# An embedding tower: seven features instead of five by one-hot products, and two PSUM banks taken in strict turns

## The edit

Features 22, 23, 24, 25 and 9, 15, 18 are now hot (six tables of 1000 rows and one of 1250, in chunks of 125 rows: 58 chunks instead of 40), and 19 features stay cold, in five groups. The two hot groups and five cold groups of a tile use the two PSUM banks strictly by turns, so the owner of a group alternates from tile to tile. Each table is loaded by two DMAs, of 112 and 13 partitions, in place of one of 125, into a staging place that overlaps the buffers of the dot products, and the product waits table by table. The one-hot matrix is made group by group, in shares placed after each cold group. Layer 1's chunks follow cold groups 0, 1, 2, 3 rather than 0, 1, 3, 5.

```diff
-    SHARES = ((0, 2), (2, 3), (3, CH))
-    LAYER1_AFTER = (0, 1, 3, 5)
+    LAYER1_AFTER = (0, 1, 2, 3)
+HOT_GROUPS = ((22, 23, 24, 25), (9, 15, 18))
+COLD_GROUPS = ((1, 2, 3, 4), (5, 6, 7, 8), (10, 11, 12, 13), (14, 19, 20, 21), (16, 17, 26))
+    def bank_and_turn(u, k, t, kind, i):
+        if kind == "cold":
+            special = {0: (0, 1, 3, 5, 6)[i], 1: EACH + NH + i, TILES - 1: NH + EACH * (TILES - 1) + i}
+            c = EACH * u + NH + NH + i
+        else:
+            special = {0: (2, 4)[i], 1: EACH + i, 2: EACH + NH + NC + i}
+            c = EACH * u - EACH + NH + i
+        if isinstance(t, int) and t in special:
+            return special[t] % 2, special[t] // 2
+        return c % 2, EACH * k + c // 2
...
-                sp.dma_start(table_of(table, s).rearrange("k (c d) -> k c d", c=CH),
-                             io[f"tbl_{f - 1}"].rearrange("(c k) d -> k c d", k=K)).then_inc(table_loaded[s], 16)
+                for k0, k1 in ((0, 112), (112, K)):
+                    sp.dma_start(staged[s][k0:k1].rearrange("k (c d) -> k c d", d=D), rows_by_chunk[k0:k1]) \
+                      .then_inc(table_loaded[s], 16)
...
+            SHARES = ((0, 0, 3), (0, 3, 6), (0, 6, ends_of[0]), (1, 0, 4), (1, 4, ends_of[1]))
...
+                for i in range(NC):
+                    empty_cold(copy, dve, 0, u, k, t, i)
+                    if i == NC - 1:
+                        next_rows(u, k, t)
+                    g, c0, c1 = SHARES[i]
...
+                        make_onehot(g, u, k + 1, t + 2, c0, c1)
...
             def tile0(u, k, t):
-                for i in range(len(groups)):
-                    transposes(0, 0, 0, i)
-                pe.wait_ge(split[2], HOT)
-                for b in (1, 0):
-                    onehot_products(b, 0, 0)
+                transposes(0, 0, 0, 0)
+                transposes(0, 0, 0, 1)
+                onehot_products(0, 0, 0, 0)
+                transposes(0, 0, 0, 2)
+                onehot_products(0, 0, 0, 1)
+                transposes(0, 0, 0, 3)
+                transposes(0, 0, 0, 4)
+                gram_wait(0, 0, 0)
...
-                for i in range(len(groups)):
+                for i in range(NC):
                     transposes(u, k, t, i)
                     for c in range(C1):
                         if behind and (LAYER1_AFTER if there(t + 1) else LAYER1_AFTER_LAST)[c] == i:
                             last = layer1_chunk(u, t - 2, c, h1p[:, c * P:(c + 1) * P])
```

More of the change, by code:

```diff
@@ L29 @@
 P = 128
-def hot_features(table_rows):
-    return [1 + i for i, n in enumerate(table_rows) if n == 1000][-5:]
+HOT_GROUPS = ((22, 23, 24, 25), (9, 15, 18))
+COLD_GROUPS = ((1, 2, 3, 4), (5, 6, 7, 8), (10, 11, 12, 13), (14, 19, 20, 21), (16, 17, 26))
+K = 125
 def build(nc, io):
@@ L51, in build @@
     assert TILES % 2 == 0 and TILES >= 6 and D == P
[L55 to L84, removed]
+    rows_of = {f: io[f"tbl_{f - 1}"].shape[0] for group in HOT_GROUPS for f in group}
+    chunks_of = {f: -(-n // K) for f, n in rows_of.items()}
@@ new lines, in build @@
+    assert all(n % K == 0 and n <= 1250 for n in rows_of.values())
+    hot = [f for group in HOT_GROUPS for f in group]
+    cold = [f for group in COLD_GROUPS for f in group]
+    assert sorted(hot + cold) == list(range(1, NF))
+    HOT, NH, NC = len(hot), len(HOT_GROUPS), len(COLD_GROUPS)
+    CH = min(chunks_of.values())
+    CHMAX = max(chunks_of.values())
+    ends_of = [max(chunks_of[f] for f in group) for group in HOT_GROUPS]
+    table_at, columns = {}, 0
+    for f in hot:
+        table_at[f] = columns
+        columns += chunks_of[f] * D
@@ new lines, in build, with long_ones, onehot_at, onehot_columns @@
+    TABLE = columns
+    row_at = {f: i for i, f in enumerate(cold)}
+    def long_ones(g):
+        return [s for s, f in enumerate(HOT_GROUPS[g]) if chunks_of[f] > CH]
+    def onehot_at(g, s, c):
+        if c < CH:
+            return (c * len(HOT_GROUPS[g]) + s) * P
+        extra = long_ones(g)
+        return (CH * len(HOT_GROUPS[g]) + (c - CH) * len(extra) + extra.index(s)) * P
+    def onehot_columns(g):
+        return (CH * len(HOT_GROUPS[g]) + (ends_of[g] - CH) * len(long_ones(g))) * P
@@ L90, in build, with of_tile @@
+    def of_tile(t, u, k):
+        return 1 - u, k + u, t + 1
     pieces, c, row = [], 0, 0
@@ L135, in build @@
         idx = [sb(f"idx{u}", [P, FIELDS], i32) for u in range(2)]
-        rows = [sb(f"rows{u}", [P, NF * D]) for u in range(2)]
+        rows = [sb(f"rows{u}", [P, len(cold) * D]) for u in range(2)]
         dense = sb("dense", [P, TILES * P])
         ident = sb("ident", [P, P])
[L139 to L145, removed]
+        stage = sb("stage", [P, CHMAX * D])
+        parts = [sb(f"table_part{i}", [K, TABLE], bf16) for i in range(3)]
+        row_of = sb("row_of", [P, CHMAX], i32)
+        row_of16 = sb("row_of16", [K, CHMAX * P], fp16)
+        hot_ids = [sb(f"hot_ids{u}", [P, HOT * P], i32) for u in range(2)]
+        hot_ids16 = [sb(f"hot_ids16_{u}", [K, HOT * P], fp16) for u in range(2)]
+        onehot = [sb(f"onehot{g}", [K, onehot_columns(g)], bf16) for g in range(NH)]
         feats = [sb(f"feats{u}", [P, P * PAD]) for u in range(2)]
-        dots = [sb(f"dots{u}", [PAD, (NF - 1) * P]) for u in range(2)]
+        dots = [sb(f"dots{u}", [P, (NF - 1) * P]) for u in range(2)]
         z = [sb(f"z{u}", [P, ZC * P]) for u in range(2)]
@@ L172, in build @@
         table_loaded = [sem(f"table_loaded{s}") for s in range(HOT)]
+        split = [sem(f"split{i}") for i in range(3)]
+        split_rest = sem("split_rest")
         weights_loaded = sem("weights_loaded")
@@ L246, in table_of @@
         def table_of(tensor, s):
-            return tensor[:, s * CH * D:(s + 1) * CH * D]
+            return tensor[:, table_at[hot[s]]:table_at[hot[s]] + chunks_of[hot[s]] * D]
+        staged, room = [], [(d, (NF - 1) * P) for d in dots] + [(stage, CHMAX * D)]
+        for f in hot:
+            n = chunks_of[f] * D
+            home = next(i for i, (_, left) in enumerate(room) if left >= n)
+            tensor, left = room[home]
+            staged.append(tensor[0:K, left - n:left])
+            room[home] = tensor, left - n
         def last_h1p(c):
@@ L303, in gather @@
                 pool.wait_ge(idx_staged, t + 1).then_inc(tiles_begun, 1)
-                for i, group in enumerate(groups):
+                for i, group in enumerate(COLD_GROUPS):
                     for f in group:
                         pool.indirect_dma_start(
-                            rows[u][:, f * D:(f + 1) * D], None, io[f"tbl_{f - 1}"][:, :],
+                            rows[u][:, row_at[f] * D:(row_at[f] + 1) * D], None, io[f"tbl_{f - 1}"][:, :],
                             bass.IndirectOffsetOnAxis(idx[u][:, f - 1:f], 0)).then_inc(gathered[u][i], 16)
-            pool.iota(row_of[:, :], [[K, CH]], base=0, channel_multiplier=1).then_inc(row_of_ready, 1)
+            pool.iota(row_of[:, :], [[K, CHMAX]], base=0, channel_multiplier=1).then_inc(row_of_ready, 1)
             pool.memset(ident[:, :], 0.0).then_inc(ident_ready, 1)
@@ L337, in copy_features, with empty_cold, empty_hot @@
             return last
[L339 to L348, removed]
+        def empty_cold(copy, eng, own, u, k, t, i):
+            b, turn = bank_and_turn(u, k, t, "cold", i)
+            if b == own:
+                eng.wait_ge(tp_ready[b], turn + 1)
+                copy_features(copy, u, b, COLD_GROUPS[i]).then_inc(tp_copied[b], 1)
+        def empty_hot(copy, eng, own, u, k, t, g):
+            b, turn = bank_and_turn(u, k, t, "hot", g)
+            if b == own:
+                eng.wait_ge(tp_ready[b], turn + 1)
+                copy_features(copy, u, b, HOT_GROUPS[g]).then_inc(tp_copied[b], 1)
         @block.vector
@@ L355, in stage_rows, with make_onehot @@
                 copy(idx[u][:, :], ids[:, bass.ds(t * FIELDS, FIELDS)]).then_inc(idx_staged, 1)
-            def make_onehot(u, t, first, last):
+            def make_onehot(g, u, k, t, first, last):
+                at = sum(len(group) for group in HOT_GROUPS[:g]) * P
+                width = len(HOT_GROUPS[g])
                 if first == 0:
                     dve.wait_ge(hot_ids16_ready, t + 1)
+                    if not isinstance(t, int) or t > 0:
+                        b, turn = bank_and_turn(1 - u, k - 1 + u, t - 1, "hot", g)
+                        dve.wait_ge(tp_ready[b], turn + 1)
                 for c in range(first, last):
-                    made = dve.tensor_tensor(
[L364 to L371, removed]
+                    here = range(width) if c < CH else long_ones(g)
+                    lo, n = here[0], len(here)
+                    assert list(here) == list(range(lo, lo + n))
+                    to = onehot_at(g, lo, c)
+                    row = row_of16[:, c * P:(c + 1) * P].rearrange("k (s b) -> k s b", s=1)
+                    made = dve.tensor_tensor(
```

(198 more changed lines are left out.)

21 lines of the change are left out of this document (9 added, 12 removed).

## The program it belongs to

```python
e = jnp.stack([tbl_0[ids[:, 0]], ..., tbl_25[ids[:, 25]]], axis=1)      # (2048, 26, 128)
# tables: one of 125000 rows, eight of 12500, eleven of 1250, six of 1000; 128 floats a row
sd = jnp.einsum('bfd,bd->bf', e, dense)
ss = jnp.einsum('bfd,bgd->bfg', e, e)
iu, ju = jnp.triu_indices(26, k=1)
z = jnp.concatenate([dense, sd, ss[:, iu, ju]], axis=1)
h = jnp.concatenate([z, dense], axis=1)                                   # (2048, 607)
h = jnp.maximum(h @ W_top1 + b_top1, 0.0)                                 # 512
h = jnp.maximum(h @ W_top2 + b_top2, 0.0)                                 # 256
y = h @ W_top3                                                            # 1
```

## The kernel as it stood

| | before |
|---|---|
| time, median of 3 (lowest, highest) | 462.15 us (461.85, 463.97) |
| profiled execution, span | 460.1 us |
| GpSimd (POOL) busy | 331.1 us, 72% |
| TensorE matmuls (PE) busy | 372.8 us, 81% |
| VectorE (DVE) busy | 212.3 us, 46% |
| ScalarE (ACT) busy | 186.2 us, 40% |
| chain that ended last | POOL 57%, issue 22%, PE 8%, SP queue 5%, DMA 4%, DVE 3% |

### Its profile

How to read it: one execution, slowest core, us unless ns; L and a number is a source line. 1 busy time by engine, 2 the same in 40 slices (tenths; PEclk the granted TensorE clock), 3 DMA queues, 4 the chain that set the end, 5 groups by cost and what they waited for, 6 DMA issues and landing times.

```text
span 460.1 us, 10211 instructions
## 1 busy us (share of the span) xinstructions
PE 372.8 (81%) x4082; PEld 360.3 (78%) x4082; DVE 212.3 (46%) x440; ACT 186.2 (40%) x329; POOL 331.1 (72%) x347
## 2 busy tenths in 40 slices
PE   0100798889999999999796979989698987979597
PEld 0100598889999999999795979989597987969496
DVE  5142455266463737373634535373453734325152
ACT  1033334245444444544352533444244533435241
POOL 6777777787777777777777777777777777777510
PEclk9999999999999999999998997999799998989889
DMA  3477323232323232324232332423223232222200
GB/s 102 149 219 210 94 75 95 54 82 62 91 60 90 58 91 57 93 55 94 53 91 57 69 78 55 96 54 93 55 64 84 56 92 56 66 56 60 56 7 12
DMA packets 28648, 36.09 MB, mean 78 GB/s; under 512 B 8914, under 2 KB 20520, under 8 KB 28503
## 3 DMA queue, kind: packets, MB, share of 16 engines
q0 software_dynamic: 10880, 22.08, 20.4%
q1 hardware_dynamic: 15931, 9.29, 7.1%
q10 hardware_dynamic: 1820, 4.48, 2.8%
HBM read 32.73 MB, written 0.01 MB: 71 GB/s over the span
## 4 chain that ended last, share of the span: by engine, by line
POOL 57%; issue 22%; PE 8%; SPq 5%; DMA 4%; DVE 3%; ACT 0%; POOLq 0%
POOL rows L306 57%; DMA table<-in_tbl 4%; SPq L274 4%; PE gp L613 3%; PE tp L586 1%; DVE feats L336 1%; SPq L277 1%; PE tp L597 1%; PE h2p L635 1%; PE gp L736 1%; PE h1p L625 1%; DMA rows<-in_tbl,idx 1%; DVE table_part L419 1%; DVE table L414 0%; ACT table_part L490 0%
## 5 line engine op out<-in xcount | busy, mean ns | idle before, releaser
L306 POOL DMA_INDIRECT rows<-in_tbl,idx x336 | 328.0, 976 | 104.2 <-issue 101.8
L613 PE MATMUL gp<-feats 128*123 128x104 f32 x1024 | 123.8, 279 | 2.8 <-ACT feats L490 1.6
L613 PEld LDWEIGHTS gp<-feats 128*123 128x123 f32 x1024 | 119.9, 196 | 4.0 <-issue 3.1
L336 DVE COPY feats<-tp 128x256 f32<-128x256 f32 (+2 forms) x80 | 49.7, 654 | 156.2 <-PE tp L586 84.1
L597 PE MATMUL tp<-ident,rows 128*128 128x128 f32 x336 | 57.3, 293 | 78.1 <-DMA rows<-in_tbl,idx 47.3
L490 ACT ACTIVATE feats<-tp 128x512 f32<-128x512 f32 (+2 forms) x96 | 64.7, 741 | 138.0 <-PE tp L597 81.3
L586 PE MATMUL tp<-onehot,table_part 125*128 125x128 bf16 x1920 | 112.2, 221 | 3.4 <-DVE onehot L363 2.8
L586 PEld LDWEIGHTS tp<-onehot,table_part 125*128 125x128 bf16 x1920 | 110.8, 99 | 4.0 <-issue 2.3
L490 ACT ACTIVATE dots<-gp 27x208 f32<-27x208 f32 x128 | 78.7, 615 | 75.2 <-PE gp L613 74.5
L597 PEld LDWEIGHTS tp<-ident,rows 128*128 128x128 f32 x336 | 39.6, 148 | 88.3 <-issue 66.4
L327 DVE COPY dots<-gp 27x208 f32<-27x208 f32 x128 | 76.8, 600 | 43.4 <-PE gp L613 42.4
(11 more groups left out here) (35 smaller groups left out, 69.4 us busy)
## 6 DMA issues: line engine op xcount, KB each, us to landing
rows<-in_tbl,idx POOLq DMA_INDIRECT x336
hot_ids<-in_hot_ids ACTq DMA_DIRECT2D x14, 312.5 KB
table<-in_tbl SPq DMA_DIRECT2D x5, 500.0 KB
dense<-in_dense_by_tile SPq DMA_DIRECT2D x1, 1024.0 KB, 7.8
hot_ids<-in_hot_ids SPq DMA_DIRECT2D x2, 312.5 KB
z<-dots SPq DMA_DIRECT2D x16, 39.0 KB
w<-in_W_top SPq DMA_DIRECT2D x1, 512.0 KB
z<-dots SPq DMA_DIRECT2D x16, 30.0 KB
```

What stands on the lines that cost most here:

```text
L306: pool.indirect_dma_start(rows[u][:, f * D:(f + 1) * D], None, io[f"tbl_{f - 1}"][:, :], bass.IndirectOffsetOnAxis(idx[u][:, f - 1:f], 0)) ...
L336: last = copy(dst[:, f:f + (n - 1) * step + 1:step, :], src[:, at:at + n, :])
L613: last = pe.matmul(gp[h % 2][0:P - PAD + NF, c * P:c * P + PER * (NF - 1)], feats[u][:, b * PAD:(b + PER - 1) * PAD + NF], batch[:, b:b + ...
```

## Timing with the edit

Run time went up by 2.7%.

The kernel after takes 475.17 us (median; 473.86 to 477.16) against 462.71 us before: a ratio of 1.027, 95% interval 1.024 to 1.030. It is slower, by 12.5 us.

The account below looks back on a forecast made before the run. GpSimd's gathers bound the kernel before, TensorE the one after: tile 2's gram products near 96 us, then 13 tiles of 26.4 us less 11 us reach 428; tail 22 and 2 outside the span give 452 us, range 440 to 466.

Parts of the forecast that it names:

- the bound moves from GpSimd to TensorE: Per tile: GpSimd falls to 24.4 us with 32 fewer gathers, TensorE rises to 25.1 us before lost cover.
- the added products cost 3.1 us a tile: TensorE's one-hot products: 174 per tile for 120, at 6.86 us per 120, so 3.1 us more.
- spread loads bring seven tables by about 32 us, and the start counts: Table loads at the start: spread over more DMA engines, seven tables land by about 32 us; the gain must come there.
- the gram products of tile 2 near 96 us: TensorE's start: after first gram products near 41 us, two long starting tiles put those of tile 2 near 96 us.
- The first gram products, set near 41 us: TensorE, tile 0: gram products start near 41 us, when 19 gathers are in, against 63.01 us before.
- the 55 forecast: TensorE's two long starting tiles, from first gram products near 41 us to those of tile 2 near 96 us.
- thirteen tiles in 332 us, 26.4 us each less 11 us for the one without products: TensorE from tile 2's gram products: 13 tiles of 26.4 us, less 11 us for the last, reach 428 us.
- The wait of 1.3 us for the lost cover: Ahead of each tile's gram products: no layer 1 chunk hides the last copy, an estimated 1.3 us more per tile.
- the 15.4 forecast: The last of the thirteen tiles: 26.4 us less 11 us, since it has no products for a next one.
- the comparison with the kernel before: Tile pace: 26.4 us, almost GpSimd's 27.0 us before, so the gain must come from the start; faster 0.73.
- The way that the prediction named for a slower kernel, loads that gain nothing: Table loads at the old rate: seven land near 55 us, ending about 474 us; slower was given 0.16.

## Looking back

### Why the prediction was wrong

It forecast 452 us, faster; measured were 475.17 us, slower. Three of its steps held and three did not.

*Held: the bound moves from GpSimd to TensorE.* GpSimd's share of the chain that ended last fell from 57% to 2%, TensorE's rose from 8% to 78%. With the products of one of the three table parts left out (116 a tile instead of 174) the kernel took 436.8 us and its chain lay on the gathers again.

*Held: the added products cost 3.1 us a tile.* One tile's products took 9.88 us where they had taken 6.86: 3.0 us more.

*Held: spread loads bring seven tables by about 32 us, and the start counts.* The last table was there at 32.6 us. With one DMA of 125 partitions per table again it came at 57.9 us and the kernel took 498.5 us, 23.4 us more. (The section "Why a DMA increments its semaphore by 16 and not by 1" of "DMA: Bandwidth & Descriptors" in the Trainium skill says that a DMA runs on the largest number of engines, up to 16, that divides the slowest dimension of both its sides; by that rule an estimate is 5 engines for 125 partitions and 16 for 112. That this one edit moved the last table by 25.3 us agrees with it; no run here counts the engines.)

*Failed: "the gram products of tile 2 near 96 us".* They started at 109.90 us, and that is 14 of the 23 us by which the forecast was too low. The first gram products, set near 41 us, came at 48.70. The prediction let the gathers decide that moment; they did not, for GpSimd issued the nineteenth at 33.30 us. Behind the last table came VectorE's own queue. Timeline of VectorE after:

```profile
34.81 1.22 DVE L444 TENSOR_TENSOR table_part<-dots,table_part 125x1024 bf16<-125x1024 f32 x1
36.02 1.26 DVE L444 TENSOR_TENSOR table_part<-stage,table_part 125x1024 bf16<-125x1024 f32 x1
37.20 1.01 DVE L344 COPY feats<-tp 128x512 f32<-128x512 f32 x1
```

VectorE splits the last tables into their bf16 parts first (L444) and only then empties the bank (L344) that the second hot group's products need by the strict turn. They start at 38.31 us and take 6.30 us for 72, where 56 ns each would be 4.0. From tile 0's gram products to those of tile 2 it then took 61.2 us for the 55 forecast. Spells at the lower clock are in it (8.74 us for gram products that took 7.12 in the kernel before, 11.50 us for products that take 9.88), and waits for VectorE's copies: 0.5 to 1.8 us in tile 1, which has no layer 1 between its transposes, and 2.31 us ahead of the gram products of tile 2.

*Failed in size: thirteen tiles in 332 us, 26.4 us each less 11 us for the one without products.* They took 339.3 us, 7 us more. The wait of 1.3 us for the lost cover was named rightly and well sized: 1.22 us where ScalarE copies the last group and 2.2 us where VectorE does, which is 1.4 us more on average than the 0.32 of before. What the sum lacked is the clock: in four tiles it fell to its lower level behind the longer wait, 1.6 us each. Without such a spell a tile takes 25.7 or 26.7 us by turns, 26.2 on average; with the four spells in, the twelve full tiles come to 26.7 us each. And the tile without products took 19.4 us for the 15.4 forecast: a second pass of layer 2 (2.05 us) stands ahead of its gram products, behind a wait of 1.23 us for ScalarE.

*Failed: the comparison with the kernel before, and so the side of the answer.* The prediction called 26.4 us a tile almost what GpSimd took (27.0), and looked for the gain in the start alone. But TensorE in the kernel before went from the gram products of tile 2 to those of tile 15 in 324.7 us, 25.0 us a tile: GpSimd gathered without a break while TensorE waited for the tables, so the first of these tiles found their rows ready and took 22.3 us. By the forecast's own 332 us these tiles were to lose some 7 us against the kernel before; they lost 14.6.

The main cause of the slower kernel is that TensorE, now the bound, stands idle ahead of every tile's gram products because the last copy has no cover and VectorE makes one-hot rows in its way, and runs on at the lower clock after some of the longer waits. With layer 1's last chunk put back behind the last transposes and the one-hot rows moved out from between the copies, and all 174 products kept, the kernel took 457.0 us: 18.2 us less, and less than the 462.3 us of the kernel before beside it. Each move alone gave 10.7 and 8.1 us. How much of this is the idle time and how much the clock was not measured apart.

The way that the prediction named for a slower kernel, loads that gain nothing, did not happen: they gained 23 us, and the kernel was slower for all that. That the time named for that way, 474 us, is so near the 475.17 measured is chance: with loads that gained nothing the kernel took 498.5 us.

### What to carry to other kernels

When work moves from the bound engine to another that was nearly full, the other can become the bound, and waits that cost it nothing before then count. In the kernel before, moving one chunk of layer 1 ahead of the last transposes left 0.33 us more open in each tile and did not slow it (460.6 us for 463.5); in the kernel after, moving that chunk back gave 10.7 us. With a third of the products left out of the kernel after, the waits of 1.22 and 2.2 us still stood there, and the gathers were the bound again. So read the waits of the engine that will be the bound, place by place, before the work is moved, and give each copy that it will wait for independent work on top. In a queue that serves the bound engine, long work that nobody waits for yet (one-hot rows for two tiles on) should not stand ahead of a copy that is waited for now.

### What the runs showed of the hardware that was not expected

TensorE's clock answered differently to waits of one length: behind 2.22 us at 163.94 us it was granted 1.00, behind 2.23 us at 216.37 us 0.58 over the next 3.1 us. With nearly the same idle time in two pieces of 0.58 and 1.39 us, a chunk of layer 1 between them, the slow spell came in one of six such tiles instead of four. The granted clock of a whole run agrees: 0.968 to 0.971 in the four runs of the kernel after, 0.978 to 0.985 in the ten of the kernel with that chunk put back.

Loading each table of 125 partitions as 112 and 13 brought the last of seven tables 25.3 us earlier, at 32.58 us in place of 57.88, with nothing else changed.
